# The first message group multiplied in halves of four tiles, as its gathers land

### What does this kernel compute?

```
N, E, D, PATHS, EXT = 1250, 20000, 512, 64, 32      # edges are sorted by dst
x = layernorm(x + experts(x, src, dst))             # first stage, about 870 us
x1 = x[src].reshape(E, 16, EXT)                     # second stage: messages
x2 = edge_attr.reshape(E, 16, EXT)
contrib = coeff[None, :, None] * x1[:, i1, :] * x2[:, i2, :]     # 64 paths
edge_out = zeros(E, 16, EXT).at[:, i3, :].add(contrib)
out = zeros(N, D).at[dst].add(edge_out.reshape(E, D))
return layernorm(x + out)
```

### What does the change do?

The first group's gathers take their indices straight from the kept table, and the first four raise a semaphore of their own, head_loaded. Ahead of its loop VectorE makes the first halves (four tiles) of chunks 0 and 1, then, after the other four gathers, their second halves. In the loop chunks 0 and 1 of every even group stand in a branch that the first turn skips. TensorE now takes tiles 0 to 3 before 4 to 7, and in chunks 0 and 1 of even groups waits for the whole product between the two halves.

```diff
--- before.py
+++ after.py
@@ -1035,6 +1035,8 @@
 
     products_ready = sem("products_ready")
 
+    head_loaded, head_ready = sem("head_loaded"), sem("head_ready")
+
     seeded, chunk_done, stored, cleared = sem("seeded"), sem("chunk_done"), sem("stored"), sem("cleared")
     squares, squares_read, first_ready = sem("squares"), sem("squares_read"), sem("first_ready")
 
@@ -1065,7 +1067,7 @@
             sp.dma_start(X2[half][0:EP, :, :], dram["edge_attr"][bass.ds(g * (G * EP), G * EP), :].rearrange("(g p) d -> p g d", p=EP)).then_inc(x2_loaded[half], 16)
 
 
-        sp.wait_ge(x1_loaded[0], 16 * G)
+        sp.wait_ge(x1_loaded[0], 16 * (G // 2))
         load(1, 1)
         with sp.Fori(1, NG // 2) as turn:
             for half in range(2):
@@ -1086,13 +1088,15 @@
 
             pool.wait_ge(products_ready, (g + 1) * NC)
             nc.gpsimd.tensor_copy(IDX[0:EP, half, :], keep["src"][:, bass.ds(g * G, G)]).then_inc(idx_ready, 1)
-            pool.wait_ge(idx_ready, g + 1)
+            pool.wait_ge(idx_ready, g)
             pool.sem_inc(waited_p, 1)
             for j in range(G):
                 nc.gpsimd.indirect_dma_start(out=X1[half][0:EP, j, :], out_offset=None, in_=dram["x_mid"],
                                              in_offset=bass.IndirectOffsetOnAxis(ap=IDX[0:EP, half, j:j + 1], axis=0)).then_inc(x1_loaded[half], 16)
 
-        gather(0, 0)
+        for j in range(G):
+            nc.gpsimd.indirect_dma_start(out=X1[0][0:EP, j, :], out_offset=None, in_=dram["x_mid"],
+                                         in_offset=bass.IndirectOffsetOnAxis(ap=keep["src"][0:EP, j:j + 1], axis=0)).then_inc(head_loaded if j < G // 2 else x1_loaded[0], 16)
         gather(1, 1)
         with pool.Fori(1, NG // 2) as turn:
             for half in range(2):
@@ -1115,6 +1119,23 @@
             return [dve.snap(r, True, min_val=0, max_val=D - EXT) for r in regs]
 
         paths, made = [None], count()
+
+        def multiply(c, half, off, tiles):
+            for j in range(PC):
+                ins = nc.vector.tensor_tensor(PR[c % 2][0:EP, tiles, j * EXT:(j + 1) * EXT], X1[half][0:EP, tiles, bass.ds(off[j], EXT)], X2[half][0:EP, tiles, bass.ds(off[PC + j], EXT)], ALU.mult)
+            return ins
+
+        off = load_paths(0)
+        dve.wait_ge(head_loaded, 16 * (G // 2))
+        dve.wait_ge(x2_loaded[0], 16 * G)
+        multiply(0, 0, off, slice(0, G // 2)).then_inc(head_ready, 1)
+        off = load_paths(1)
+        multiply(1, 0, off, slice(0, G // 2)).then_inc(head_ready, 1)
+        off = load_paths(0)
+        dve.wait_ge(x1_loaded[0], 16 * (G // 2))
+        multiply(0, 0, off, slice(G // 2, G)).then_inc(products_ready, 1)
+        off = load_paths(1)
+        multiply(1, 0, off, slice(G // 2, G)).then_inc(products_ready, 1)
 
         def products(g, half, turn):
             if half == 0:
@@ -1122,15 +1143,23 @@
             for c in range(NC):
                 off = paths[0]
 
-
-                dve.wait_ge(chunk_done, g * NC + c + 1)
-                dve.sem_inc(waited_v, 1)
-                if c == 0:
-                    dve.wait_ge(x1_loaded[half], turn * (16 * G) + 16 * G)
-                    dve.wait_ge(x2_loaded[half], turn * 16 + (16 if half else 16 * G))
-                for j in range(PC):
-                    ins = nc.vector.tensor_tensor(PR[c % 2][0:EP, :, j * EXT:(j + 1) * EXT], X1[half][0:EP, :, bass.ds(off[j], EXT)], X2[half][0:EP, :, bass.ds(off[PC + j], EXT)], ALU.mult)
-                ins.then_inc(products_ready, 1)
+                def chunk():
+
+
+                    dve.wait_ge(chunk_done, g * NC + c + 1)
+                    dve.sem_inc(waited_v, 1)
+                    if c == 0:
+                        dve.wait_ge(x1_loaded[half], turn * (16 * G) + 16 * (G if half else G // 2))
+                        dve.wait_ge(x2_loaded[half], turn * 16 + (16 if half else 16 * G))
+                    multiply(c, half, off, slice(0, G)).then_inc(products_ready, 1)
+
+                if half == 0 and c < 2:
+
+                    with dve.If(turn > 0):
+                        chunk()
+                        dve.sem_inc(waited_v, 1)
+                else:
+                    chunk()
 
                 if (half, c) != (1, NC - 1):
                     paths[0] = load_paths((c + 1) % NC)
@@ -1305,8 +1334,14 @@
         def window(g, c, bank, half, which, flags):
 
 
+            late = half == 0 and c < 2
+
+
             here = pe.snap(flags, min_val=0, max_val=2 ** G - 1)
-            for tiles in (range(G // 2, G), range(G // 2 - 1, -1, -1)):
+            for tiles in (range(0, G // 2), range(G // 2, G)):
+                if late and 0 not in tiles:
+                    pe.wait_ge(products_ready, (g + 2) * NC + c + 1)
+                    pe.sem_inc(waited_t, 1)
                 with pe.If(here % 2 ** (G // 2) > 0 if 0 in tiles else here >= 2 ** (G // 2)):
                     for j in tiles:
                         with pe.If(here % 2 ** (j + 1) >= 2 ** j):
@@ -1319,8 +1354,14 @@
             for c in range(NC):
                 pe.wait_ge(first_ready, g + 1)
                 pe.wait_ge(seeded, g * NC + c + 1)
-                pe.wait_ge(products_ready, (g + 2) * NC + c + 1)
-                pe.sem_inc(waited_t, 1)
+                if half == 0 and c < 2:
+                    pe.wait_ge(head_ready, c + 1)
+                    with pe.If(turn > 0):
+                        pe.wait_ge(products_ready, (g + 2) * NC + c + 1)
+                        pe.sem_inc(waited_t, 1)
+                else:
+                    pe.wait_ge(products_ready, (g + 2) * NC + c + 1)
+                    pe.sem_inc(waited_t, 1)
                 with pe.If(hi - lo > 1):
                     with pe.If(hi - lo < 3):
                         window(g, c, other_bank[:, c, :], half, 1, flags[half][1])
```

### What did one profiled run look like?

The page is one execution under the profiler, slowest core; times in us unless marked ns, Lnnn a source line. Parts: engine busy times, 40 slices in busy tenths (PEclk is TensorE's granted clock), DMA queues, the critical chain, the costliest instruction groups (busy, mean ns, idle before and its releaser), DMA issues. The chain is left out here.

```text
span 1541.8 us, 26937 instructions
## 1 busy us (share of the span) xinstructions
PE 1432.3 (93%) x6114; PEld 791.3 (51%) x6115; DVE 935.2 (61%) x2471; ACT 503.4 (33%) x1033; POOL 403.2 (26%) x332
## 2 busy tenths in 40 slices
PE   7999899999999899999999379999999999999970
PEld 6989784444444566665666134444444444444430
DVE  7988724100111366556667577777777767667788
ACT  3011120000000455555555403324343534544410
POOL 0000003100000133332332355354255344334300
PEclk8999999999999999999999789999999999999995
DMA  4000234032120433343433245455454445443501
GB/s 143 0 0 0 89 126 151 35 115 100 44 95 35 151 121 118 123 126 110 146 126 126 82 140 162 132 145 160 124 148 145 136 116 149 146 124 120 163 1 67
DMA packets 96796, 167.27 MB, mean 108 GB/s; under 512 B 36398, under 2 KB 36649, under 8 KB 96685
## 3 DMA queue, kind: packets, MB, share of 16 engines
q1 hardware_dynamic: 50989, 90.27, 17.4%
q0 software_dynamic: 45696, 75.84, 17.3%
HBM read 139.83 MB, written 26.07 MB: 108 GB/s over the span
## 5 line engine op out<-in xcount | busy, mean ns | idle before, releaser
L1314 PE MATMUL ps<-PR,S 125*128 125x512 f32 x1352 | 596.7, 601 | 32.3 <-issue 32.0
L1314 PEld LDWEIGHTS ps<-PR,S 125*128 125x128 f32 x1352 | 248.4, 191 | 341.6 <-issue 341.6
L1092 POOL DMA_INDIRECT X<-x_mid,IDX x160 | 264.9, 1656 | 60.8 <-issue 42.7
L1132 DVE TENSOR_TENSOR PR<-X,X 125x256 f32 x640 | 218.1, 416 | 87.5 <-PE ps L1315 73.2
L1132 DVE TENSOR_TENSOR PR<-X,shared_kept 125x256 f32 x640 | 218.2, 416 | 78.8 <-PE ps L1315 77.0
L684 DVE TENSOR_TENSOR RL<-H,RH 128x512 fp32r<-128x512 f32 x240 | 156.6, 683 | 101.0 <-ACT RH L420 84.2
L944 PE MATMUL ps<-W,shared_kept 128*128 x384 | 178.1, 597 | 1.1 <-ACT shared_kept L439 1.1
L677 DVE TENSOR_TENSOR AG<-ps,BB 128x512 f32<-128x512 f32 x40 | 27.5, 691 | 235.4 <-PE ps L894 235.1
L894 PE MATMUL ps<-W,shared_kept 128*128 128x512 f32 x320 | 142.5, 598 | 0.4 <-DVE AG L677 0.4
L894 PE MATMUL ps<-W,XT 128*128 128x512 f32 x320 | 140.6, 592 | 0.0
L813 PE MATMUL ps<-W 125*128 125x128 bf16 x1960 | 122.7, 220 | 0.0
(11 more groups left out here) (197 smaller groups left out, 1228.8 us busy)
## 6 DMA issues: line engine op xcount, KB each, us to landing
shared_kept<-in_edge_attr SPq DMA_DIRECT2D x10, 2000.0 KB
X<-in_edge_attr SPq DMA_DIRECT2D x9, 2000.0 KB
hidden<-H SPq DMA_DIRECT2D x40, 256.0 KB, 2.0
W<-in_Wl SPq DMA_DIRECT2D x8, 1024.0 KB, 6.0
W<-in_Wr SPq DMA_DIRECT2D x8, 1024.0 KB, 8.7
BB<-in_bl SPq DMA_DIRECT2D x28, 256.0 KB, 4.2
counts<-X SPq DMA_DIRECT2D x10, 640.0 KB, 3.0
X<-x_mid,IDX POOLq DMA_INDIRECT x160, 7.3
```

Of the source, the lines that this page charges most:

```text
L1092: nc.gpsimd.indirect_dma_start(out=X1[half][0:EP, j, :], out_offset=None, in_=dram["x_mid"], in_offset=bass.IndirectOffsetOnAxis(ap=IDX[0: ...
L1132: ins = nc.vector.tensor_tensor(PR[c % 2][0:EP, :, j * EXT:(j + 1) * EXT], X1[half][0:EP, :, bass.ds(off[j], EXT)], X2[half][0:EP, :, bass ...
L1314: nc.tensor.matmul(bank, onehot, PR[c % 2][0:EP, j, :], start=False, stop=True, skip_group_check=True)
```

### How long did it take before?

| what | us |
|---|---|
| median of three runs (lowest, highest) | 1547.51 (1543.76, 1547.93) |
| profiled execution, and its span | 1543.53, 1541.8 |
| first gather starts, of eight that start 1.5 apart | 872.28 |
| VectorE waits for the eight gathers before its first multiplication | 8.18 |
| first seven multiplications, from start to start | 0.29 to 0.39 |
| TensorE busy in the span | 1432.3 (93%) |
| TensorE busy from 920 to 1450 (530 us) | 528.8 |
| granted clock of TensorE, 872 to 892 / 899 to 1450 | 0.50 / 1.00 |

### What happened to the run time?

New time over old: 1.0053, so slower.

The changed kernel takes 1555.45 us (median of six runs, 1552.18 to 1559.92) against 1547.87 of the kernel before: a ratio of 1.0053, 95% interval 1.0038 to 1.0068. It is slower, by about 8 us. The first stage is the same in both, but its length moves by some microseconds from run to run, so in the traces I count from the write of x_mid that ends it.

A forecast was written before the change was run, and what follows sets the result against it. The prediction took the chain from gathers through VectorE's first chunks to TensorE's start as the bound; chunk 1 ending about 908 to 910 instead of 911.0 gained 1 to 3 us, giving 1545.5 us, between 1540 and 1549.5.

The forecast's parts named there:

- Chunk 2's product just in time: Start of the message loop: chunk 2's product, started on VectorE after 902.7, would be ready just in time for TensorE.
- VectorE's 1.5 us of idle time a chunk hides the new branches: Later in the loop: a VectorE chunk of 5.4 us against TensorE's 6.97; the 1.5 us between should hide new branches.
- never short of work: TensorE, after its start at 895.24 in the kernel before: only bringing its second and third chunk forward reaches the end.
- A half multiplication of about 0.32 us: VectorE's head: half the elements, but register operations of 0.07 us between multiplications, so about 0.32 us each.
- my 5.2: VectorE's head: estimated 5.2 us per half chunk, from half multiplications of about 0.32 us.
- a gain of 7 us: Faster case: if half multiplications really take 0.2 us, the gain is 7 us, about 1540.5 us.
- 902.7: Predicted trace time, in us, at which VectorE's four half chunks end, instead of 899.4 for the whole chunks before.
- The first gather 1.1 us sooner: Ahead of the loop: the first gather no longer waits for the copied indices, 871.16 to 872.28, saving 1.1 us.
- TensorE starts near 888: Ahead of the loop: TensorE starts near trace time 888 us instead of 895.24, finishing the first half near 893.
- The way to slower that I named: VectorE's longer run blocks second-group gathers and branches use its idle time: about 1553 us; slower by over 0.3%, chance 0.09.

### Why was the prediction wrong?

The forecast was 1 to 3 us faster; the kernel became about 8 us slower. The main cause is a pair of losses that outweigh a real gain. The gain is in the head, the part that the change puts ahead of the loop: the first group's chunks 0 and 1, multiplied in halves.

First, VectorE's sequencer loads the path offsets of the two chunks that the first turn skips: three loads of 2.1 us stand between the head and chunk 2, TensorE is idle for 7.01 us and then runs chunk 2 in 9.38 us. With the two loads moved into the skipped branch TensorE is idle for 2.76 us and runs chunk 2 in 7.13; the group's last chunk ends 7.4 us sooner, counted from the write of x_mid that ends the first stage, and the ratio to the time of the kernel before falls from 1.0053 to 1.0025. Second, the new form of TensorE's code in the loop costs 0.31% (0.17 to 0.45), 4.8 us, when it is put into the kernel before alone. Without either, with the first turn written out ahead of a loop in the old form, the halves gain: the ratio was 0.9983 (0.9972 to 0.9995), about 2.6 us less.

The parts, -2.6, +7.4 and +4.8, make 9.6 us, against 8.2 measured with an interval of 5.9 to 10.5. Of these the 7.4 is from single traces; by the times the two loads are worth 0.28%, 4.3 us, between 1.4 and 7.3. Counted in the traces from the write of x_mid to the end of the span, the three parts are -2.3 (671.7 against 674.0), +6.8 (682.4 against 675.6 with the loads moved) and +3.6 (677.6 against 674.0), together 8.1, against 8.4 for the whole change; each comes from one trace.

That a load is in VectorE's way could be seen before: in the kernel before, the chain that ended last has the end of one (L1114 there) among the multiplications ahead of TensorE's start.

```profile
891.00 0.34 DVEq L1114
```

Step by step:

- **Chunk 2's product just in time: the step that failed first.** The prediction had chunk 2's product ready as TensorE came to it; it counted the multiplications on VectorE and took the skipped chunks to cost nothing. The diff shows the loads outside the branch, and the line above was there to see. Chunk 2's multiplications began 6.84 us after the head's last. In the trace of after, the six loads of 32 offsets between 889 and 911 us took 2.10 to 2.13 us each. The Trainium skill, in "DMA: Bandwidth & Descriptors", Latency and other measured facts, has a floor of about 600 ns for a tensor_load; the loads of 32 registers in this trace lie above it, at 3.5 times that.
- **VectorE's 1.5 us of idle time a chunk hides the new branches: the step that failed second.** It asked about VectorE alone, and on VectorE it seems right, since its branches added nothing on top of TensorE's (1.0028 with both, 1.0031 with TensorE's alone). But TensorE got new branches, a new wait and a new order of tiles as well, and I had myself written that it is never short of work: there was no idle time to hide them in. From 930 to 1510 us it stood idle, with nothing in the profile to wait for, 0.9 us before, 4.0 after, and 3.8 with its new form alone. After, that is six pauses of up to 1.04 us, four at the starts of turns and two at the starts of their second groups. Which part of the new form makes them stays open.
- **A half multiplication of about 0.32 us: mis-sized.** Sixteen took 3.32 us, 0.21 us each. I read the pace of whole multiplications as the sequencer's limit; it wasn't. But a half chunk still took 4.4 to 4.8 us from start to start, near my 5.2 by luck, for another reason: a path load stands between two half chunks, and gaps of 1.03 to 1.50 us open there. So the multiplications went at nearly the 0.2 us for which I had named a gain of 7 us, but the head gained 4.4. (The sum itself was off too: four half chunks of 5.2 us from 881.2 end at 902.0, and 902.7 has 0.7 us more that no row accounts for.) Between the first two whole chunks no gap shows (32 multiplications in 10.82 us). The Trainium skill, in "TensorE: Matmul & The Clock Gate", Architectural detail, gives VectorE a strict queue of eight instructions. By that rule, as an estimate, eight whole multiplications at 0.338 us cover 2.7 us, more than a load, and eight half ones at 0.21 us only 1.7. The gaps in the trace agree with it in kind, not in size: 0.4 us would be left of a load of 2.1, and the gaps were 1.03 to 1.50.
- **The first gather 1.1 us sooner: wrong.** It starts 4.31 us after the write of x_mid starts, before 4.43. The copy of the indices was not what held it: without the copy, the gather waits until the write of x_mid has landed.
- **TensorE starts near 888, 20.2 us after the write: measured 19.9, by two errors that cancel.** The fourth gather's rows landed 14.9 us after the write (880.60 + 6.00 - 871.73) and not 13.4, and the first half product took 3.4 us and not 5.2. TensorE ended chunk 1 38.6 us after the write, where I had 40 to 42: the head gained 4.4 us, more than the 1 to 3 forecast, and lost it before chunk 2.
- **The way to slower that I named, about 1553 us by gathers of the second group held back by a longer VectorE and by branches that use up its idle time, did not come about.** The last of these gathers starts 33.7 us after the write, before 35.9, and VectorE's branches cost nothing measurable. That its 1553 us lie near the measured 1555 is luck: the slower side had the wrong mechanism and too small a chance.

The clock's part is in the rows of after: the granted clock in the stretch 918 to 921, just after TensorE's 7 us of idle time, was 0.50, the level of 1.2 GHz, and 0.91 in the next six microseconds:

```profile
918.00:921.00 3.00, 3.00 (x4) 1.03 (x4) 3.00 (x11) 0.00 (x0) 0.00 (x0) 0.50 0.03 12
921.00:927.00 6.00, 6.00 (x15) 2.66 (x14) 0.74 (x3) 0.00 (x0) 3.23 (x4) 0.91 0.23 72
```

Chunk 2 took 9.38 us there and 7.13 with the loads moved, where TensorE was idle for 2.76 us only. So the lower clock costs about 2.3 us of the 9.4 that go between chunk 1 and chunk 3, and it goes away with the loads.

### What carries over to other kernels?

A loop turn that is skipped is not free: what stands outside the branch (here register loads of 2.1 us) runs with nothing to hide behind, so move it inside, or leave it out of a turn that is written out ahead of the loop. Count the loads in the trace afterwards: a load whose result nothing uses may not be made at all. When work is cut into halves, the fixed costs between the pieces stay whole. Ask of every engine that gets a new branch or wait whether that engine has idle time; for the one that sets the pace, half a microsecond at each of ten turns (4.8 us in all) outweighs a one-time gain of 2.6.

### What did the runs show of the hardware that was not expected?

- Two chunks in branches that are never taken, put into the written-out first turn of VectorE's code together with their path loads, made the kernel slower by 0.0196 + 0.0017 = 2.1%, some 33 us, of which 7.3 belong to the start. The rest lies in the loop, though nothing in the loop's source had changed: VectorE waited 34.0 us in 12 pauses after 930 us, with nothing in the profile to wait for, the longest 6.1, and an instruction queue carried 40 packets more (123 against 83). These two numbers suggest that the loop's code was fetched again in its turns; it was not tried by itself, so the cause stays open.
- The gain of the halves meets its next limit at once. In the kernel with the halves and neither loss (the first turn written out, the loop in its old form), the second group's first chunk waited for the edges' own rows, whose transfer took 27.58 us, and TensorE stood for 1.21 us ahead of it.
